# A layernorm, attention and gated feed-forward block on eight cores: scales and biases in one four-row load, biases spread in fp32 and added behind the products, block 7 and 13 of the down weights scaled on VectorE

## The chip, the cores and the metric

The kernel runs on the 8 cores of one Trainium2 chip. Each core gets its own 256 tokens and the whole set of weights, and no core waits for another inside the kernel. The metric is the device time in microseconds (us) of the slowest core. In the names of the profile PE is TensorE, PEld its weight loads, DVE VectorE, ACT ScalarE, POOL GpSimd and SP SyncE, which issues the DMAs.

## The reference

```python
xn = _layernorm(x)                                  # over 512 columns
x = x + attention(xn) + ffn(xn)

# attention, for each token by itself
q = einsum('bse,edh->bsdh', xn, Wq) + bq            # d 16, h 32
k = einsum('bse,edh->bsdh', xn, Wk) + bk            # d 16, h 8, repeated 4 times
v = einsum('bse,edh->bsdh', xn, Wv) + bv
scores = einsum('bsdh,bseh->bsde', q, k) / sqrt(16) # 16 x 16 for each token
out = einsum('bsde,bseh->bsdh', softmax(scores), v)

# feed-forward: 512 -> 1792 -> 512, weights with one scale for each 128 x 128 block
g = xn @ (w1 * w1_scale).T
u = xn @ (w3 * w3_scale).T
y = (silu(g) * u) @ (w2 * w2_scale).T
```

x is 2 x 1024 x 512 fp32, that is 2048 tokens, 256 for each core.

## The kernel before

A core's 256 tokens are two tiles of 128. The feed-forward part is cut into 14 blocks (n = 0 to 13) of 128 hidden columns. Each block has three matrices, gate, up and down, all of 128 x 512. Each engine's order is written out by hand, and the engines meet through semaphores.

Every product is made in three parts, with each factor split into a high part of type fp32r and the rest (`hi` and `lo`): hi x hi, hi x lo and lo x hi. So for each block VectorE scales gate and up (`scale_gate_up`, L628; for the first blocks matrix by matrix, L622), ScalarE makes the high part (`gate_up_hi`, L408), and GpSimd subtracts to get the low part (`gu_lo`, L510). For down, ScalarE scales by four small products (`down_scale`, L423) or VectorE does it in one (`scale_down`, L633, for the blocks in `DN_SCALED_BY_DVE`: 0, 1 and 8), ScalarE makes the high part (`down_hi`, L433) and GpSimd the low part (`down_lo`, L515). TensorE runs `gate_up(n)` (L302, 24 products) and then `down(n - 2)` (L317, 6 products). ScalarE takes the silu of gate (L448) and the high part of the hidden block (L454); VectorE makes the product with up (L640) and the low part (L646). I call the work for one n a step.

The front goes like this. SP issues the loads, the two x tiles first, then the first gate matrix, the first up matrix and the rest. TensorE runs ten matmuls on zeros (`warm`, L216), spreads the row of scales over all partitions by a product with ones (`spread_scales`, L232, fp32), and runs four more. VectorE computes the layernorm, whose last steps are `guess` (L584) and `rstd` (L588), together with ScalarE, which does `centre` (L376), `square_roots` (L371), `copy_scales` (L398) and `normalize`. TensorE then transposes the tokens and starts on block 0.

The biases: GpSimd clears two tiles, ScalarE loads the scales and twice the biases behind that, GpSimd splits the biases into high and low rows (L528, L531). TensorE starts the sums of keys, values and queries with a product of ones and these rows (`spread_biases`, L241), once for each token tile: for tile 0 ahead of `first_gate_up`, for tile 1 in step 3.

In step 3 TensorE computes keys, values and queries of both tiles (`keys_values_queries`, L254, 12 products of 384 columns for a tile). Their query weights are summed on VectorE (`sum_query_weights`, L651), split on ScalarE (L390), and VectorE makes the low part (`query_weights_lo`, L656) behind the scaling of block 4. The results are moved by ScalarE (`move_queries_keys_values`, L439 to L442), and VectorE's attention pieces follow one by one in steps 4 to 12 (`after_step`). ScalarE takes the exponential in step 8 (`EXP_STEP`), and VectorE's scaling of gate and up runs ahead by the table `SCALE_AT`. The last two blocks' down products close the kernel (`last_downs`), VectorE adds them to the tokens (L771, L776), and SP stores.

```python
SCALE_AT = {n: [n + 3] for n in range(4, EXP_STEP)} | {n: [n + 2] for n in range(EXP_STEP + 1, NBLK - 2)}
SPLIT_AT = {n: [n + 2] for n in range(4, NBLK - 2)}
DN_AT = {n: [n - 1] for n in range(4, NBLK - 2)} | {NBLK - 2: [NBLK - 3, NBLK - 2], LAST: [LAST]}
DN_SCALED_BY_DVE = [0, 1, EXP_STEP]
```

Of the kernel before, what the change touches and what calls it, by code (L numbers as in the profile page):

```python
# [5 lines left out]
F32 = mybir.dt.float32  # L6
BF16 = mybir.dt.bfloat16
F32R = mybir.dt.float32r
# [7 lines left out]
WARM_UP, WARM_UP_MORE = 10, 4  # L16
# [3 lines left out]
def fused_block(nc: bass.Bass, x, scales, biases, wq, wkv_all, first_gate, first_up, gu_all, dn_all, out):  # L20
# [14 lines left out]

    BIAS_LO = 32
    BY_MATRIX = 4
    assert TILES == 2 and T <= BANK and DH == P and DH * REP == E == BANK and TILES * 2 * DH <= BANK
    assert NBLK * SCALES <= BANK and NBLK == 14 and biases.shape == (REP, QKV)
# [39 lines left out]
    with ExitStack() as ctx:  # L79
# [6 lines left out]
        def sem(name):  # L86
# [20 lines left out]
        scale_row = sb("scale_row", [P, NBLK * SCALES])  # L107
        bias_raw = sb("bias_raw", [P, QKV])
        bias_parts = sb("bias_parts", [P, QKV], F32R)
# [4 lines left out]
        ones_r = sb("ones_r", [P, P], F32R)  # L114
# [34 lines left out]
        gu_in = [sem(f"gu_in{n}") for n in range(NBLK)]  # L149
        dn_in = [sem(f"dn_in{n}") for n in range(NBLK)]  # L150
        up0_in, scales_in, bias_in, wkv_in, wq_in, stored = (
            sem(s) for s in ("up0_in", "scales_in", "bias_in", "wkv_in", "wq_in", "stored"))

        bias_cleared, warm_up_set, eps_set, ones_set, row_cleared, ident_set, ln_ops, sqrt_done, centred, xn_act_done, xn_dve_done, t_done = (
            sem(s) for s in ("bias_cleared", "warm_up_set", "eps_set", "ones_set", "row_cleared", "ident_set", "ln_ops", "sqrt_done", "centred",
                             "xn_act_done", "xn_dve_done", "t_done"))
        xhi_done, xlo_done, ones_r_set, bias_hi_done, bias_lo_done = (
            sem(s) for s in ("xhi_done", "xlo_done", "ones_r_set", "bias_hi_done", "bias_lo_done"))
# [25 lines left out]
        def _(sp):  # L184
            def load_gate_up(n):
                sp.dma_start(w_raw[:, n, GATE:UP + 1], gu_all[n - 1]).then_inc(gu_in[n], 16)
# [26 lines left out]
        def _(pe):  # L213
# [606 lines left out]
```

## Time and profile before

| | |
|---|---|
| time, median of 3 runs | 86.24 us (86.1 to 86.45) |
| the profiled execution | 85.56 us |
| its span (slowest core, core 6) | 83.7 us |
| spans of the other seven cores | 77.7 to 78.9 us |
| PE busy | 74.4 us, 89% of the span |
| DVE busy | 67.8 us, 81% |
| POOL busy | 58.3 us, 70% |
| ACT busy | 55.5 us, 66% |
| DMA | 13.73 MB, busy up to about 52 us of 83.7 |

The profile follows one execution on its slowest core. Busy shares are averages over stages with different limits, so they are read stage by stage. The profiled execution took 1.86 us more than its span, for what lies around the program, and 0.68 us less than the median of the runs without a profile.

### The profile page before, as it was taken

What the parts mean: (1) busy time and instruction counts of PE and PEld (TensorE: products, weight loads), DVE (VectorE), ACT (ScalarE), POOL (GpSimd) and SP (SyncE); (2) the same over time, 40 slices, a digit from 0 to 9 for tenths busy, and PEclk for the clock granted to TensorE, in tenths of its full rate; (3) what the DMA queues carried; (4) which work ended last, traced back from release to release, by engine and by line L of the source; (5) the groups of instructions that cost most, each with busy time, mean ns of one, the idle gap of its engine ahead of it and who ended that gap; (6) DMA issues with size and microseconds to landing.
All of it is one profiled execution on the core that took longest, in us unless ns stands there. A gap on an engine that the chain in (4) does not pass through costs nothing.

```text
span 83.7 us, 1392 instructions; the slowest of 8 cores (77.7 to 83.7 us)
## 1 busy us (share of the span) xinstructions
PE 74.4 (89%) x476; PEld 65.7 (78%) x476; DVE 67.8 (81%) x86; ACT 55.5 (66%) x124; POOL 58.3 (70%) x45
## 2 busy tenths in 40 slices
PE   3992899999996089999999999999999999999970
PEld 1350799998984089999999898989888889899560
DVE  1098999974999993199999999569699999997470
ACT  0743897977089013387877878799939797999200
POOL 6015297999999806506979797945977989989600
PEclk9999999999999956999999999999999999999999
DMA  0999989999899999999981000000000000000015
GB/s 9 224 234 306 319 180 401 309 321 320 311 355 337 335 368 338 291 286 343 361 294 52 0 0 0 0 0 0 0 8 0 0 0 0 0 0 0 8 56 195
DMA packets 5208, 13.73 MB, mean 164 GB/s; under 512 B 585, under 2 KB 850, under 8 KB 5074
## 3 DMA queue, kind: packets, MB, share of 16 engines
q1 hardware_dynamic: 5184, 13.63, 51.0%
q8 instruction: 4, 0.07, 0.3%
q14 instruction: 2, 0.02, 0.1%
q10 hardware_dynamic: 18, 0.01, 0.1%
HBM read 13.12 MB, written 0.52 MB: 163 GB/s over the span
## 4 chain that ended last, share of the span: by engine, by line
DVE 36%; PE 30%; ACT 13%; issue 9%; DMA 4%; POOL 2%; POOLq 2%; ACTq 0%; DVEq 0%
PE ps_g L302 9%; PE ps_y L317 7%; PE ps_u L302 7%; DVE wqkv_lo L656 7%; DVE w_raw L628 5%; ACT w_raw L423 4%; DVE w_raw L622 4%; DMA acc<-x 4%; PE ps_g L254 3%; DVE wq_sum L651 3%; DVE ps_u L640 2%; POOL dn_lo L515 2%; DVE wq_raw L701 2%; DVE att_out L706 2%; PE ps_kv L254 2%
## 5 line engine op out<-in xcount | busy, mean ns | idle before, releaser
L510 POOL TENSOR_TENSOR gu_lo<-w_raw,gu_hi 128x1024 fp32r<-128x1024 f32 x10 | 24.5, 2448 | 4.8 <-ACT gu_hi L408 4.8
L515 POOL TENSOR_TENSOR dn_lo<-w_raw,dn_hi 128x512 fp32r<-128x512 f32 x14 | 19.0, 1354 | 8.6 <-ACT dn_hi L433 8.6
L408 ACT CAST gu_hi<-w_raw 128x1024 fp32r<-128x1024 f32 x10 | 10.5, 1048 | 6.8 <-DVE w_raw L628 6.8
L423 ACT ACTIVATE w_raw<-w_raw,scale 128x128 f32<-128x128 f32 x44 | 14.1, 398 | 0.0
L628 DVE TENSOR_TENSOR w_raw<-w_raw,ps_scale 128x1024 f32<-128x1024 f32 x10 | 12.1, 1213 | 0.0
L317 PE MATMUL ps_y<-dn_lo,h_hi 128*128 128x512 f32 x26 | 10.2, 393 | 0.1
L317 PE MATMUL ps_y<-dn_hi,h_lo 128*128 128x512 f32 x26 | 10.3, 397 | 0.0
L317 PE MATMUL ps_y<-dn_hi,h_hi 128*128 128x512 f32 x26 | 10.3, 395 | 0.0
L302 PE MATMUL ps_g<-xT_hi,gu_lo 128*128 128x256 f32 x52 | 8.6, 288 | 0.3 <-POOL gu_lo L510 0.2
L433 ACT CAST dn_hi<-w_raw 128x512 fp32r<-128x512 f32 x14 | 8.7, 622 | 0.3
L646 DVE TENSOR_TENSOR h_lo<-ps_u,h_hi 128x256 fp32r<-128x256 f32 x14 | 5.9, 420 | 3.2 <-ACT h_hi L454 3.2
L302 PEld LDWEIGHTS ps_g<-xT_hi,gu_hi 128*128 128x128 f32 x52 | 7.8, 189 | 0.8
L302 PE MATMUL ps_u<-xT_hi,gu_lo 128*128 128x256 f32 x52 | 8.4, 283 | 0.0
L302 PE MATMUL ps_u<-xT_lo,gu_hi 128*128 128x256 f32 x52 | 8.4, 283 | 0.0
L302 PE MATMUL ps_u<-xT_hi,gu_hi 128*128 128x256 f32 x52 | 8.3, 283 | 0.0
L302 PE MATMUL ps_g<-xT_lo,gu_hi 128*128 128x256 f32 x52 | 8.3, 283 | 0.0
L302 PE MATMUL ps_g<-xT_hi,gu_hi 128*128 128x256 f32 x52 | 8.3, 282 | 0.0
L448 ACT ACTIVATE gate<-ps_g 128x256 f32<-128x256 f32 x14 | 5.3, 381 | 4.0 <-PE ps_g L302 4.0
L302 PEld LDWEIGHTS ps_g<-xT_hi,gu_lo 128*128 128x128 f32 x52 | 7.1, 191 | 0.9 <-POOL gu_lo L510 0.8
L302 PEld LDWEIGHTS ps_u<-xT_hi,gu_lo 128*128 128x128 f32 x52 | 7.2, 192 | 0.0
L302 PEld LDWEIGHTS ps_g<-xT_lo,gu_hi 128*128 128x128 f32 x52 | 7.2, 192 | 0.0
L302 PEld LDWEIGHTS ps_u<-xT_lo,gu_hi 128*128 128x128 f32 x52 | 7.2, 192 | 0.0
(124 smaller groups left out, 151.7 us busy)
## 6 DMA issues: line engine op xcount, KB each, us to landing
w_raw<-gu_all SPq DMA_DIRECT2D x13, 512.0 KB, 15.7
w_raw<-dn_all SPq DMA_DIRECT2D x14, 256.0 KB, 15.5
wq_raw<-wq SPq DMA_DIRECT2D x1, 1024.0 KB, 13.2
acc<-x SPq DMA_DIRECT2D x2, 256.0 KB, 3.5
wkv<-wkv_all SPq DMA_DIRECT2D x1, 512.0 KB, 10.5
w_raw<-first_gate SPq DMA_DIRECT2D x1, 256.0 KB, 5.6
w_raw<-first_up SPq DMA_DIRECT2D x1, 256.0 KB, 6.1
out<-acc SPq DMA_DIRECT2D x1, 256.0 KB, 2.0
```

Of the source, the lines that this page charges most:

```text
L254: last = pe.matmul(to, a[:, kb, cols], w[:, kb].rearrange("p m n -> p (m n)"), start=False, stop=(i == len(parts) - 1))
L302: last = pe.matmul(ps_m[:, n % 2, 0:T], w[:, n % GU_RING, m, kb * P:(kb + 1) * P], xt[:, kb, :], start=(i == 0), stop=(i == len(parts) - 1))
L317: last = pe.matmul(to, h[:, t * P:(t + 1) * P], w[:, cols], start=first and i == 0, stop=final and i == 2)
L408: nc.scalar.copy(gu_hi[:, n % GU_RING], w_raw[:, n, GATE:UP + 1]).then_inc(gu_hi_done, 1)
L423: last = nc.scalar.mul(w, w, scale[:, n, s:s + 1])
L433: nc.scalar.copy(dn_hi[:, n % DN_RING], w_raw[:, n, DOWN]).then_inc(dn_hi_done, 1)
L448: nc.scalar.activation(gate[:, n % H_RING], ps_g[:, n % 2, 0:T], ACT.Silu).then_inc(silu_done, 1)
L510: nc.gpsimd.tensor_tensor(gu_lo[:, n % GU_RING], w_raw[:, n, GATE:UP + 1], gu_hi[:, n % GU_RING].bitcast(F32), ALU.subtract).then_inc(gu_l ...
L515: nc.gpsimd.tensor_tensor(dn_lo[:, n % DN_RING], w_raw[:, n, DOWN], dn_hi[:, n % DN_RING].bitcast(F32), ALU.subtract).then_inc(dn_lo_done, 1)
L628: nc.vector.tensor_tensor(w, w, scale_operand(scale_ps[:, n], 0, 2 * KB), ALU.mult).then_inc(gu_scaled, 1)
L646: nc.vector.tensor_tensor(h_lo[:, n % H_RING], ps_u[:, n % 2, 0:T], h_hi[:, n % H_RING].bitcast(F32), ALU.subtract).then_inc(hlo_done, 1)
L656: nc.vector.tensor_tensor(wqkv_lo[:, :, 2], wq_sum[:], wqkv_hi[:, :, 2].bitcast(F32), ALU.subtract).then_inc(wq_lo_done, 1)
```

## The change

All scales and biases come in one array of four rows, by one DMA that ScalarE issues first and without a wait. GpSimd no longer clears or splits anything for them. The scales and the biases are spread by fp32 products with four rows of ones, the biases once, into the memory of tile 0's keys, values and queries; ScalarE copies them from there (`copy_biases`) before the products begin. The products of keys, values and queries start their sums themselves. VectorE adds the biases while it moves the results, in place of ScalarE's copies, in two calls around `scale_gate_up(6)`.

Fourteen matmuls on zeros become eight (six and two). ScalarE's `copy_scales` moves ahead of `centre`. Gate and up of block 1 come by two DMAs in place of one. VectorE scales gate and up of blocks 11, 12 and 13 one step earlier (in steps 8, 9 and 10), and it scales down for blocks 0, 1, 7 and 13, where it was 0, 1 and 8.

```diff
-WARM_UP, WARM_UP_MORE = 10, 4
+WARM_UP, WARM_UP_MORE = 6, 2
-    SCALE_AT = {n: [n + 3] for n in range(4, EXP_STEP)} | {n: [n + 2] for n in range(EXP_STEP + 1, NBLK - 2)}
+    SCALE_AT = {n: [n + 3] for n in range(4, NBLK - 3)}
-    DN_SCALED_BY_DVE = [0, 1, EXP_STEP]
+    DN_SCALE_AT = {EXP_STEP - 1: [EXP_STEP - 1], NBLK - 3: [LAST]}
+    DN_SCALED_BY_DVE = [0, 1, EXP_STEP - 1, LAST]
...
-            sp.dma_start(w_raw[:, 0, GATE], first_gate).then_inc(gu_in[0], 16)
-            sp.dma_start(w_raw[:, 0, UP], first_up).then_inc(up0_in, 16)
-            load_gate_up(1)
+            for n in range(2):
+                sp.dma_start(w_raw[:, n, GATE], gates[n]).then_inc(gu_in[n], 16)
+                sp.dma_start(w_raw[:, n, UP], ups[n]).then_inc(up_in[n], 16)
...
-                pe.wait_ge(scales_in, 16)
+                pe.wait_ge(constants_in, 16)
                 pe.wait_ge(ones_set, 1)
-                pe.matmul(ps_scale[:, 0:NBLK * SCALES], ones[:], scale_row[:], start=True, stop=True
+                pe.matmul(ps_scale[:, 0:NBLK * SCALES], ones[0:REP, :], rows[:, 0:NBLK * SCALES], start=True, stop=True
                           ).then_inc(scale_spread, 1)
...
-            def spread_biases(t):
-                pe.matmul(keys_values_queries_of(t), ones_r[:], bias_parts[:], start=True, stop=False)
+            def spread_biases():
+                pe.matmul(keys_values_queries_of(0), ones[0:REP, :], rows[:, NBLK * SCALES:], start=True, stop=True
+                          ).then_inc(bias_spread, 1)
...
             warm(WARM_UP)
             spread_scales()
+            spread_biases()
             warm(WARM_UP_MORE)
...
-            pe.wait_ge(bias_lo_done, 1)
-            spread_biases(0)
             first_gate_up()
...
                     pe.wait_ge(silu_done, n + 1)
-                    spread_biases(1)
                     keys_values_queries(1)
...
-            def move_queries_keys_values():
-                act.wait_ge(qkv_done, TILES)
...
+            def copy_biases():
+                act.wait_ge(bias_spread, 1)
+                nc.scalar.copy(bias[:], ps_kv[:].rearrange("p t n -> p (t n)")[:, 0:QKV]).then_inc(bias_copied, 1)
...
-            act.wait_ge(row_cleared, 1)
-            act.dma_start(scale_row[0:1, :], scales).then_inc(scales_in, 16)
-            act.wait_ge(bias_cleared, 1)
-            for row in (0, BIAS_LO):
-                act.dma_start(bias_raw[row:row + REP], biases).then_inc(bias_in, 16)
+            act.dma_start(rows[:], constants).then_inc(constants_in, 16)
             act.wait_ge(eps_set, 1)
             nc.scalar.activation(warm[:, 0:1], eps[:], ACT.Sqrt, bias=eps[:])
+            copy_scales()
             centre()
             square_roots()
-            copy_scales()
             normalize()
...
             hidden_hi(2)
+            copy_biases()
             query_weights_hi()
...
             gate_up_hi(5)
-            move_queries_keys_values()
...
-            nc.gpsimd.memset(scale_row[:], 0.0).then_inc(row_cleared, 1)
-            nc.gpsimd.memset(bias_raw[:], 0.0).then_inc(bias_cleared, 1)
...
-            nc.gpsimd.tensor_copy(bias_parts[:], bias_raw[:]).then_inc(bias_hi_done, 1)
...
-            nc.gpsimd.tensor_tensor(low, bias_raw[BIAS_LO:BIAS_LO + REP], low.bitcast(F32), ALU.subtract
-                                    ).then_inc(bias_lo_done, 1)
...
+            def move_queries_keys_values(t):
+                dve.wait_ge(qkv_done, t + 1)
+                of_tile = ps_g[:, 1] if t else ps_kv[:].rearrange("p t n -> p (t n)")
+                nc.vector.tensor_tensor(query[:, t], of_tile[:, 2 * DH:QKV], bias[:, 2 * DH:QKV], ALU.add
+                                        ).then_inc(query_moved, 1)
+                dve.wait_ge(query_moved, t + 1)
+                nc.vector.tensor_tensor(ps_kv[:, t], of_tile[:, 0:2 * DH], bias[:, 0:2 * DH], ALU.add).then_inc(kv_moved, 1)
...
             scale_gate_up(5)
+            move_queries_keys_values(0)
             scale_gate_up(6)
+            move_queries_keys_values(1)
             key_products(0)
...
-                if n == EXP_STEP:
-                    scale_down(n)
+                for b in DN_SCALE_AT.get(n, []):
+                    scale_down(b)
```

## Rows read from the trace of the kernel before

**Rows 1.** The cores: span and mean granted TensorE clock, cores 0 and 6.

```profile
core 0: 78.9 us, clock 1.000
...
core 6: 83.7 us, clock 0.980
```

**Rows 2.** Core 6, timeline of step 3: start, duration, engine, line, [idle before <- releaser].

```profile
23.02 2.44 POOL L550 TENSOR_TENSOR wqkv_lo<-wkv,wqkv_hi 128x1024 fp32r<-128x1024 f32 x1
...
24.04 5.51 DVE L656 TENSOR_TENSOR wqkv_lo<-wq_sum,wqkv_hi 128x512 fp32r<-128x512 f32 x1
24.16 1.05 ACT L408 CAST gu_hi<-w_raw 128x1024 fp32r<-128x1024 f32 x1 [0.22 <-DVE w_raw L628]
...
25.39 2.39 POOL L510 TENSOR_TENSOR gu_lo<-w_raw,gu_hi 128x1024 fp32r<-128x1024 f32 x1
...
27.73 1.27 POOL L515 TENSOR_TENSOR dn_lo<-w_raw,dn_hi 128x512 fp32r<-128x512 f32 x1
...
29.69 1.62 PE L254 MATMUL ps_kv<-wqkv_lo,xT_hi 128*128 128x384 f32 x4 [3.23 <-DVE wqkv_lo L656]
```

**Rows 3.** Core 1, timeline of the same stretch.

```profile
23.62 1.97 DVE L656 TENSOR_TENSOR wqkv_lo<-wq_sum,wqkv_hi 128x512 fp32r<-128x512 f32 x1
```

**Rows 4.** Core 6, timeline: block 7 in step 8, first gate products of steps 10 to 13.

```profile
55.39 1.26 ACT L423 ACTIVATE w_raw<-w_raw,scale 128x128 f32<-128x128 f32 x4
...
57.38 1.29 POOL L515 TENSOR_TENSOR dn_lo<-w_raw,dn_hi 128x512 fp32r<-128x512 f32 x1 [2.10 <-ACT dn_hi L433]
...
59.78 0.64 PE L302 MATMUL ps_g<-xT_hi,gu_hi 128*128 128x256 f32 x4
...
64.49 0.64 PE L302 MATMUL ps_g<-xT_hi,gu_hi 128*128 128x256 f32 x4
...
69.15 0.64 PE L302 MATMUL ps_g<-xT_hi,gu_hi 128*128 128x256 f32 x4
...
73.41 0.64 PE L302 MATMUL ps_g<-xT_hi,gu_hi 128*128 128x256 f32 x4
```

**Rows 5.** Core 6, timeline: the last down products.

```profile
78.59 0.46 PE L317 MATMUL ps_y<-dn_hi,h_lo 128*128 128x512 f32 x1
...
79.19 0.19 PEld L317 LDWEIGHTS ps_y<-dn_lo,h_hi 128*128 128x128 f32 x1 [0.46 <-POOL dn_lo L515]
```

**Rows 6.** Core 6, timeline of the layernorm.

```profile
5.20 0.72 ACT L376 ACTIVATE xn<-acc,less_mean 128x512 f32<-128x512 f32 x1 [1.36 <-DVE less_mean L573]
...
6.49 0.98 POOL L531 TENSOR_TENSOR bias_parts<-bias_raw,bias_parts 4x384 fp32r<-4x384 f32 x1
6.74 0.76 DVE L584 TENSOR_TENSOR guess<-std,inverse 128x2 f32<-128x2 f32 x1
...
7.73 0.16 DVE L588 SCALAR_TENSOR_TENSOR rstd<-newton,guess 128x2 f32<-128x2 f32 x1
```

**Rows 7.** Core 5, timeline: when the biases had landed (GpSimd's first read).

```profile
5.54 0.51 POOL L528 CAST bias_parts<-bias_raw 128x384 fp32r<-128x384 f32 x1 [3.37 <-DMA bias_raw<-biases]
```

**Rows 8.** Core 4, timeline: the same read.

```profile
7.00 0.54 POOL L528 CAST bias_parts<-bias_raw 128x384 fp32r<-128x384 f32 x1 [4.82 <-DMA bias_raw<-biases]
```

**Rows 9.** Core 6, timeline: warm-up matmuls and the issue of the biases' loads.

```profile
1.26 4.45 PE L216 MATMUL ps_g<-warm_up 128*128 128x512 bf16 x10 [1.26 <-DVE warm_up L729]
...
1.61 0.60 ACTq L460 DMA_DIRECT2D bias_raw<-biases  x2
```

**Rows 10.** Core 1, timeline: the copy of the scales behind their spread.

```profile
6.30 0.30 ACT L398 COPY scale<-ps_scale 128x168 f32<-128x168 f32 x1 [0.48 <-PE ps_scale L232]
```

**Rows 11.** Core 6, timeline: TensorE's first gate products, behind tile 0's bias product.

```profile
9.88 0.90 PE L268 MATMUL ps_g<-xT_hi,gu_hi 128*128 128x256 f32 x4 [0.15 <-ACT xT_hi L394]
```

**Rows 12.** The page's DMA issues: what, queue, count, KB each, median us to landing.

```profile
w_raw<-gu_all SPq DMA_DIRECT2D x13, 512.0 KB, 15.7
```

**Rows 13.** Core 6, the chain that ended last, tile 1's bias product: start, us, what.

```profile
31.31 0.32 PE ps_g L241
```

**Rows 14.** Core 6, timeline: ScalarE before the query weights' high part.

```profile
23.03 0.62 ACT L390 CAST wqkv_hi<-wq_sum 128x512 fp32r<-128x512 f32 x1 [2.68 <-DVE wq_sum L651]
```

More of the change, by code:

```diff
@@ L15, with fused_block @@
 EPS = 1e-5
-WARM_UP, WARM_UP_MORE = 10, 4
+WARM_UP, WARM_UP_MORE = 6, 2
 GATE, UP, DOWN = 0, 1, 2
-def fused_block(nc: bass.Bass, x, scales, biases, wq, wkv_all, first_gate, first_up, gu_all, dn_all, out):
+def fused_block(nc: bass.Bass, x, constants, wq, wkv_all, gates, ups, gu_all, dn_all, out):
     T, E = x.shape
@@ L106, in fused_block @@
         wqkv_lo = sb("wqkv_lo", [P, KB, 3, DH], F32R)
-        scale_row = sb("scale_row", [P, NBLK * SCALES])
-        bias_raw = sb("bias_raw", [P, QKV])
-        bias_parts = sb("bias_parts", [P, QKV], F32R)
+        rows = sb("rows", [REP, NBLK * SCALES + QKV])
+        bias = sb("bias", [P, QKV])
         scale = sb("scale", [P, NBLK, SCALES])
@@ L149, in fused_block @@
         gu_in = [sem(f"gu_in{n}") for n in range(NBLK)]
+        up_in = [sem(f"up_in{n}") for n in range(2)]
         dn_in = [sem(f"dn_in{n}") for n in range(NBLK)]
[L151 to L155, printed above, removed]
+        constants_in, wkv_in, wq_in, stored = (
+            sem(s) for s in ("constants_in", "wkv_in", "wq_in", "stored"))
+        warm_up_set, eps_set, ones_set, ident_set, ln_ops, sqrt_done, centred, xn_act_done, xn_dve_done, t_done = (
+            sem(s) for s in ("warm_up_set", "eps_set", "ones_set", "ident_set", "ln_ops", "sqrt_done", "centred",
                              "xn_act_done", "xn_dve_done", "t_done"))
-        xhi_done, xlo_done, ones_r_set, bias_hi_done, bias_lo_done = (
-            sem(s) for s in ("xhi_done", "xlo_done", "ones_r_set", "bias_hi_done", "bias_lo_done"))
+        xhi_done, xlo_done, bias_spread, bias_copied = (
+            sem(s) for s in ("xhi_done", "xlo_done", "bias_spread", "bias_copied"))
         scale_spread, scale_copied = (sem(s) for s in ("scale_spread", "scale_copied"))
@@ L185, in load_gate_up @@
             def load_gate_up(n):
-                sp.dma_start(w_raw[:, n, GATE:UP + 1], gu_all[n - 1]).then_inc(gu_in[n], 16)
+                sp.dma_start(w_raw[:, n, GATE:UP + 1], gu_all[n - 2]).then_inc(gu_in[n], 16)
             def load_down(n):
@@ L248, in keys_values_queries @@
                     if i == 0:
+                        if t == 0:
+                            pe.wait_ge(bias_copied, 1)
                         pe.wait_ge(wkv_hi_done, 1)
@@ L253, in keys_values_queries @@
                         pe.wait_ge(wq_lo_done, 1)
-                    last = pe.matmul(to, a[:, kb, cols], w[:, kb].rearrange("p m n -> p (m n)"), start=False,
+                    last = pe.matmul(to, a[:, kb, cols], w[:, kb].rearrange("p m n -> p (m n)"), start=i == 0,
                                      stop=(i == len(parts) - 1))
@@ L616, in scale_matrix @@
             def scale_matrix(n, m):
-                if m == GATE:
+                if m == UP and n < len(up_in):
+                    dve.wait_ge(up_in[n], 16)
+                else:
                     dve.wait_ge(gu_in[n], 16)
```

34 lines of the change are left out of this document (9 added, 25 removed).

## The prediction

> **What bounds the kernel now.** I read the spans of the cores first. Seven cores end within 1.2 us of each other, and core 6, which sets the time, ends about 5 us behind core 0 [rows 1]. So the first question is what core 6 does that the others don't. The chain that ended last names it at once: its largest single piece is one VectorE instruction, L656, and the timeline of step 3 shows it beside GpSimd [rows 2]. L656 subtracts one tile in SBUF from another. It starts at 24.04, while GpSimd works on L550, and it ends at 29.55: after L550, after L510 and after L515, some 0.55 us behind the end of the last of them. On core 1 the same instruction starts in the same place and takes 1.97 us, so there it goes behind L550 alone [rows 3]. The other six cores look like core 1 (none took longer). So L656 waits for GpSimd's instruction to end, and on core 6 it let two more go first. TensorE sat idle for 3.23 us there, and its first products after that, four in 1.62 us, ran at the lower of its two clocks [rows 2].
>
> The Trainium skill, "SBUF — State Buffer", section "Who interferes with whom", has this pair: a VectorE instruction with two inputs in SBUF contends with a GpSimd instruction that reads SBUF, and the second to issue blocks until the first finishes. Core 1 agrees; core 6 doesn't, since L510 and L515 began after L656 and still ran first. By the rule no core would lose the 5 us; what that would give is rival A.
>
> Apart from that stall TensorE is the bound. From step 4 on its steps take 4.26 us, as from 69.15 to 73.41, except two: step 10 takes 4.71 and step 11 takes 4.66 [rows 4]. There GpSimd's low parts come late, because ScalarE, after the exponential, first scales block 7's down weights (four products in 1.26 us) and only then makes their high part: GpSimd waited 2.10 us for it [rows 4]. The last wait is at the end, for block 13's low part [rows 5]. In the front the layernorm sets the start, and in it `guess` takes 0.76 us, until GpSimd's L531 ends [rows 6].
>
> **The front: +0.4 us.** The sums go by the profiled execution, 85.56 us on core 6. Without GpSimd's work on the biases `guess` should take about as long as `rstd`, 0.16 instead of 0.76 [rows 6]: a gain of 0.6, the most there is, as the x tiles' landing stays. Against it, ScalarE now can't centre before the scales have landed, been spread and copied. When the four rows land, the trace doesn't show. The biases were issued at 1.61 [rows 9] over 0.60 us and read at 5.54 on the first core and 7.00 on the last [rows 7, 8]: 3.3 to 4.8 us from the end of the issue. The new load needn't wait for a clearing; I put its issue at 0.8, which makes 4.1 to 5.6. I take 4.4, near the early end, since only the x tiles are issued beside it. From there I estimate 1.1 for the spread (the tenth warm-up ended at 5.71 [rows 9] and core 1's copy began at 6.30 [rows 10], which with a weight load in front is 0.6 to 1.2), 0.30 for the copy [rows 10], 0.72 for centring [rows 6], as much as the copy for the square root, 0.56 for `guess` to `rstd` without the wait (7.89 less 6.74 less 0.6) [rows 6] and 0.1 for the hand-overs: `rstd` ends 3.08 us after the landing, at 7.48 instead of 7.89. That is 0.4 gained; the ends are 0.6 gained and, for a landing at 5.6, 0.8 lost.
>
> The warm-up: six matmuls at 0.45 us apiece [rows 9] end at 3.9, then the spread of the scales (1.1), that of the biases (by 384 columns to 168, 1.4 to 2.7) and two more matmuls keep TensorE busy from 4.4 to 7.8 or 9.1. The transposes can start about 8.1, so the long end would cost 1.0; I take the middle, and nothing. Before, the scales' spread and four more matmuls followed the ten, and the first four products took 0.90 us with a wait among them [rows 11], less than the 1.3 that half the clock would make of 0.64 [rows 4]. I count on the higher clock again, and cost this at nothing, with 2.8 us as the other end: block 0's 24 products are two thirds of the columns of a step of 4.26 us [rows 4], and at the lower clock they would take that much longer. Nothing excludes that end; it is a case of its own below. The extra DMA for block 1 is one more issue on SP's queue, ahead of all later loads, but these land some 15 us after their issue [rows 12], so the transfers limit them and not the issues: nothing.
>
> **The biases: +0.32 us.** Two products leave TensorE. Tile 0's lay under a wait: the first gate products behind it still waited 0.15 us for ScalarE's tokens [rows 11], so it gives nothing. Tile 1's is on the path, 0.32 us on core 6 [rows 13], half of it where the clock is up. `copy_biases` reads 384 columns on ScalarE where ScalarE otherwise waits 2.68 us for the sum of the query weights [rows 14]; 384 columns should take between one and three times the 0.30 that 168 take [rows 10], and are covered. If that cover were gone, L390 and all behind it would be late by as much. VectorE's two moves wait for TensorE; behind the first stands `scale_gate_up(6)`, needed in step 4 only, behind the second `key_products(0)`, which waited for the same results before. They are two adds for each tile, no longer together than 2 us by L656 without its wait (0.55 for 512 columns), ScalarE's three copies fall away, and VectorE waits idle before the attention now: nothing, and if that idle time were gone, the attention would start late by their length.
>
> **Steps 8 to 11: +0.85 us.** ScalarE's four scalings of block 7 leave step 8 (1.26 us [rows 4]), so block 7's high part, then GpSimd's L515 and L510, come that much earlier. The gap that they open in step 10 is 4.71 less 4.26, 0.45 us [rows 4]. Block 8's scalings come back to ScalarE in step 9, where it also reloads its silu table; but it enters that step 1.26 us earlier, and VectorE has scaled block 11 by then, so I find GpSimd's low part of block 11 about 1.1 us earlier than now, 0.2 us ahead of need. Step 11 then gives its 0.40 [rows 4]. VectorE gets one scaling of a down block in step 7, behind the scores that the exponential waits for, and in step 8 a gate and up block for a down block, where nothing but the attention is behind it. Bounds: 0 (rival C) to 0.85; I take 0.85.
>
> **The end: +0.37 us.** Block 13's scaling leaves ScalarE's last step; VectorE does it in step 11, which loses one `scale_gate_up` in return. The low part's weight load comes at 79.19; the product before it began at 78.59 and the next would follow after 0.23, at 78.82 [rows 5]. These 0.37 go. What is late next is GpSimd itself, behind block 12, by my count half a us before need.
>
> **The sum:** 0.4 + 0.32 + 0.85 + 0.37 = 1.94, so 85.56 becomes 83.62 under the profiler. The runs without it stood 0.68 higher (86.24): **84.3 us**. This holds L656's wait as it is: nothing in the order of VectorE, ScalarE or GpSimd around it changes. ScalarE's high part of block 4 ends at 25.21 [rows 2], 0.25 before L550 ends, so L510 stands ready when L656 could go, as before; all three move with the front.
>
> **Rivals.** *A: no core loses at L656.* For it: only one core of eight did, so a slight shift between the engines may be enough; if the query weights' landing came to hold VectorE back by over 0.25 us, L510 would no longer be ready. Against it: the three timed runs lie within 0.35 us of each other and near the profiled one, so some core lost in each. Its time: core 0's 78.9 plus 1.86 around it, less 1.94, plus 0.16 for the bias product at the higher clock, plus 0.68: 79.7 us. *B: the four rows land late.* Place: ScalarE's wait in front of `centre`. `rstd` ends 3.08 us behind the landing, so the front loses from 4.81 on, and the kernel is slower than before once the landing is 1.54 later still, past 6.35. At 7.00, the latest that the biases were read [rows 8], it is 86.9 us. For it: that reading; against: the new load is issued 0.8 us sooner. *C: the delay moves on.* Block 8's scaling in step 9 takes back what block 7's gave: 85.15 us. *D: the clock stays low through block 0:* 84.3 and 2.8, 87.1 us. *That the change does nothing:* the removed work is on the path at two ends [rows 5, 6], so I give it no chance of its own.
>
> **How the numbers follow.** Forecast 0.50 (83.8 to 85.5 with the ends of the front and half of step 10's gap), A 0.28, C 0.10, B 0.08, D 0.04. Below 79.0 and above 85.5 lie B, D and a little of A and of the forecast's edge, some 2 in 10, so the range is 79.0 to 85.5. A measurement can tell about 0.5% from no change here. Faster: the first three, less 0.03 for the edge, 0.85. Slower: D and over half of B, 0.09. Same: 0.06.
>
> **What would show it.** `guess` at 0.16 to 0.2 us; `rstd` ending near 7.5 on the slowest core; steps 10 and 11 at 4.26; no wait for block 13's low part; one core with L656 at some 5.5 us. I am wrong if no core has such an L656 (A), if ScalarE's copy of the scales starts past 6.4 (B), if steps 10 and 11 together still take over 8.9 us (C), or if four of block 0's products take twice the 0.64 us that they take later [rows 4] (D).

## The result, and the profile of the kernel after

The kernel after took **87.37 us** (median of 4 runs, 87.21 to 87.53), the kernel before 86.25 beside it (86.1 to 86.45): a ratio of 1.0133 with a 95% interval of 1.0097 to 1.0168. The forecast was 84.3 us and faster. It is 1.1 us slower, outside the range. (Of the last two runs below medians stand without a ratio, since one die of that chip ran at a lower clock than the other in all of them.)

The view of the cores, read first again. Columns: span, mean granted TensorE clock.

```profile
core 0: 83.8 us, clock 0.855
core 1: 85.5 us, clock 0.853
...
core 3: 85.7 us, clock 0.813
```

Against [rows 1] two things are new. No core stands 5 us behind the others, and in this execution no core has the clock of 1.00 that nearly all had before: the means are 0.81 to 0.86. The windows of core 3, the slowest, show where. The columns are the stretch, its length, busy time of PE, PEld, DVE, ACT and POOL (with instruction counts), granted clock, DMA share and GB/s.

```profile
7.00:10.00 3.00, 2.11 (x9) 1.86 (x10) 2.89 (x8) 1.63 (x4) 0.73 (x1) 0.59 0.97 294
10.00:14.50 4.50, 4.50 (x21) 4.21 (x21) 3.99 (x7) 3.79 (x9) 3.08 (x4) 0.51 0.92 279
14.50:18.00 3.50, 3.50 (x31) 3.50 (x31) 2.79 (x6) 3.17 (x8) 3.50 (x3) 1.00 1.07 359
18.00:50.00 32.00, 32.00 (x200) 30.63 (x200) 25.11 (x30) 20.05 (x46) 24.59 (x15) 0.81 0.81 268
50.00:82.00 32.00, 32.00 (x197) 29.93 (x196) 26.83 (x32) 22.94 (x49) 23.06 (x13) 0.81 0.00 1
```

There are two separate losses of clock. From 7.6 to 14.4 us TensorE has its lower level, 1.2 GHz (0.50), and does only 21 products in 4.5 us; then it has 1.00 for under 4 us, and from 18 us to the end it has 0.81 of its upper level, 2.4 GHz. In the second stretch PE is busy without a break, in both windows. The timeline of the same core shows the first loss product by product, and what the change's other parts did (TensorE, ScalarE's copy of the scales, the layernorm):

```profile
1.26 2.74 PE L215 MATMUL ps_g<-warm_up 128*128 128x512 bf16 x6 [1.26 <-DVE warm_up L718]
...
3.93 0.64 PE L231 MATMUL ps_scale<-rows,ones 4*128 4x168 f32 x2
4.41 0.80 PE L240 MATMUL ps_kv<-rows,ones 4*128 4x384 f32 x2
4.61 0.30 ACT L398 COPY scale<-ps_scale 128x168 f32<-128x168 f32 x1 [1.67 <-PE ps_scale L231]
...
5.15 0.60 PE L215 MATMUL ps_g<-warm_up 128*128 128x512 bf16 x2
...
6.74 0.16 DVE L564 TENSOR_TENSOR guess<-std,inverse 128x2 f32<-128x2 f32 x1
...
7.13 0.16 DVE L568 SCALAR_TENSOR_TENSOR rstd<-newton,guess 128x2 f32<-128x2 f32 x1
...
7.89 1.08 PE L225 MATMUL ps_y<-ident,xn 128*128 128x128 f32 x4 [2.13 <-DVE xn L574]
...
9.74 1.56 PE L270 MATMUL ps_g<-xT_hi,gu_hi 128*128 128x256 f32 x4
...
11.10 1.05 PE L270 MATMUL ps_u<-xT_hi,gu_hi 128*128 128x256 f32 x4
...
14.94 0.64 PE L304 MATMUL ps_g<-xT_hi,gu_hi 128*128 128x256 f32 x4
...
51.14 0.70 PE L304 MATMUL ps_g<-xT_hi,gu_hi 128*128 128x256 f32 x4
...
60.69 0.70 PE L304 MATMUL ps_g<-xT_hi,gu_hi 128*128 128x256 f32 x4
...
65.46 0.70 PE L304 MATMUL ps_g<-xT_hi,gu_hi 128*128 128x256 f32 x4
...
70.24 0.70 PE L304 MATMUL ps_g<-xT_hi,gu_hi 128*128 128x256 f32 x4
...
75.01 0.70 PE L304 MATMUL ps_g<-xT_hi,gu_hi 128*128 128x256 f32 x4
...
82.83 0.30 PE L319 MATMUL ps_scale<-dn_lo,h_hi 128*128 128x256 f32 x1
```

`guess` and `rstd` came as forecast, 0.16 us and an end at 7.29 [rows 6]. But the warm-up's work is over at 5.75, TensorE then has nothing to do for 2.13 us, and the transposes and block 0 run at half speed: the first four gate products take 1.56 where they took 0.90 [rows 11], the next four 1.05 where four take 0.64 [rows 4]. Core 1, the second slowest, comes to the same by another way:

```profile
6.07 1.03 PE L215 MATMUL ps_g<-warm_up 128*128 128x512 bf16 x2
8.14 1.09 PE L225 MATMUL ps_y<-ident,xn 128*128 128x128 f32 x4 [1.04 <-DVE xn L574]
```

Its warm-up's work lasts to 7.10, and the transposes still run at the lower level: there the clock had not risen yet, and did only at 13.7. So it is on five of the eight cores, with rises at 9.4 to 13.7 us; on cores 3, 4 and 6 the clock rose at 4.0 to 4.3 and fell at 7.4 to 7.8. (Ahead of the first change that a core records, the views give its clock as 1.00 whatever the level; there the level is read from the durations of products.)

Block 1 starts at 14.94 on core 3; in the profiled run of before it started at 12.23 to 13.39 on the eight cores, in this one at 12.79 to 14.94, and the three cores that start last (3, 1 and 7, at 14.35 or later) are the three that end last. From step 4 on every step takes 4.77 us, as steps 10, 11 and 12 from 60.69 to 65.46, 70.24 and 75.01, where it was 4.26 and, in steps 10 and 11, 4.71 and 4.66 [rows 4]. L635, the line that was L656, took 0.68 to 1.89 us on the eight cores; none lost 5 us [rows 2, 3].

### The profile page after: what moved, and what is told of

It reads as the page before. It is cut to its first block, busy times and chain, and to the rows that moved or that the text cites. A ratio compares the mean times of both kernels' runs of the same rounds, so it can differ in the third digit from the quotient of the medians.

```text
span 85.7 us, 1372 instructions; the slowest of 8 cores (83.7 to 85.7 us)
## 1 busy us (share of the span) xinstructions
PE 79.7 (93%) x470; PEld 72.6 (85%) x470; DVE 65.4 (76%) x91; ACT 54.5 (64%) x118; POOL 55.7 (65%) x40
## 4 chain that ended last, share of the span: by engine, by line
PE 88%; DVE 4%; DMA 4%; issue 1%; DVEq 0%
PE ps_u L304 24%; PE ps_g L304 24%; PE ps_y L319 24%; DMA acc<-x 4%; PE ps_kv L256 3%; PE ps_g L256 3%; PE ps_g L270 2%; PE ps_y L225 1%; PE ps_g L285 1%; PE ps_u L270 1%; PE ps_g L276 1%; PE ps_u L225 1%; PE ps_scale L319 1%; PE ps_kv L319 1%; PE ps_u L285 1%; DVE stats L549 1%
## 5 line engine op out<-in xcount | busy, mean ns | idle before, releaser
L423 ACT ACTIVATE w_raw<-w_raw,scale 128x128 f32<-128x128 f32 x40 | 12.9, 402 | 0.0
L319 PE MATMUL ps_y<-dn_hi,h_lo 128*128 128x512 f32 x26 | 11.3, 434 | 0.0
L319 PE MATMUL ps_y<-dn_hi,h_hi 128*128 128x512 f32 x26 | 11.3, 434 | 0.0
L319 PE MATMUL ps_y<-dn_lo,h_hi 128*128 128x512 f32 x26 | 11.2, 432 | 0.0
L619 DVE TENSOR_TENSOR ps_u<-gate,ps_u 128x256 f32<-128x256 f32 x14 | 5.9, 424 | 5.3 <-PE ps_u L304 4.5
L304 PEld LDWEIGHTS ps_g<-xT_hi,gu_hi 128*128 128x128 f32 x52 | 8.8, 214 | 0.9
L304 PE MATMUL ps_u<-xT_hi,gu_hi 128*128 128x256 f32 x52 | 9.1, 302 | 0.0
L304 PEld LDWEIGHTS ps_g<-xT_hi,gu_lo 128*128 128x128 f32 x52 | 8.0, 218 | 0.0
L304 PEld LDWEIGHTS ps_u<-xT_hi,gu_hi 128*128 128x128 f32 x52 | 8.0, 218 | 0.0
L304 PEld LDWEIGHTS ps_u<-xT_lo,gu_hi 128*128 128x128 f32 x52 | 8.0, 218 | 0.0
```

Source lines behind the costliest of these rows:

```text
L304: last = pe.matmul(ps_m[:, n % 2, 0:T], w[:, n % GU_RING, m, kb * P:(kb + 1) * P], xt[:, kb, :], start=(i == 0), stop=(i == len(parts) - 1))
L319: last = pe.matmul(to, h[:, t * P:(t + 1) * P], w[:, cols], start=first and i == 0, stop=final and i == 2)
L423: last = nc.scalar.mul(w, w, scale[:, n, s:s + 1])
L619: nc.vector.tensor_tensor(up, gate[:, n % H_RING], up, ALU.mult).then_inc(prod_done, 1)
```

## The experiments

The theory behind them: the shorter warm-up costs 1.5 us and more on the slowest cores; and with a TensorE step of 4.77 us the waits that the rest of the change removes are covered anyway. The rivals: the front doesn't matter; the rest of the change gains nothing at any clock; the low clock in the front is chance. The expectations' absolute times of the first set start from the 86.25 us above. The chips that these runs got gave the kernel before 84.0 to 84.3 us, and the last of them 86.6, so I compare within each set.

**The kernel before once more**, unchanged, twice, the second time as the other half of a pair.

> The kernel before, unchanged, to see whether its profiled execution (clock at 1.00, one core held up for 5 us by L656) is like its others. Theory (the limit on the clock is common to both kernels): most of its runs have mean granted clocks of 0.83 to 0.86 on nearly all cores, spans of 83 to 85 us, a granted clock of 0.81 from about 18 us on, and no core with an L656 of 5 us. Rival 1 (only the change brings the lower clock): clocks at 0.98 to 1.00 in all runs, seven cores at 78 to 79 us and one near 84, held up by L656.

> The kernel before, unchanged, with its own profile, as the other half of the pair with the two below. Theory: the granted clock falls to 0.81 at 16 to 19 us. If it is back at 1.00 by 55 us, the time is 83.9 to 84.4; if it stays at 0.81, about 86.2, with every step from 4 on at 4.77 us or more.

Measured: 84.27 us beside 84.23 (ratio 1.0002, 0.997 to 1.0035), and 83.91 beside 84.19 (0.9969, 0.9919 to 1.0019). Spans of 81.3 to 82.5 us, clocks 0.93 to 0.95, and no instruction L656 above 1.88 us. Two windows of core 5 of the first of these (columns as above):

```profile
18.00:48.00 30.00, 30.00 (x186) 28.68 (x186) 23.73 (x23) 19.30 (x46) 24.21 (x14) 0.81 0.84 283
49.00:79.00 30.00, 29.43 (x198) 26.36 (x197) 27.32 (x31) 23.32 (x53) 22.95 (x13) 1.00 0.01 1
```

So 0.81 comes to the kernel before as well, and the profiled execution that the prediction was made against, with 1.00 throughout and one core held up, was not like the others with a trace. On these chips, though, the clock is back at 1.00 for good at 47 to 54 us. So the theory was wrong here about how long the 0.81 lasts, and rival 1, that only the change brings the lower clock, was wrong too.

**The warm-up**: of before in after, of after in before, and ten matmuls behind the spreads.

```diff
-WARM_UP, WARM_UP_MORE = 6, 2      # kernel after
+WARM_UP, WARM_UP_MORE = 10, 4
...
-WARM_UP, WARM_UP_MORE = 10, 4     # kernel before
+WARM_UP, WARM_UP_MORE = 6, 2
...
-WARM_UP, WARM_UP_MORE = 6, 2      # kernel after
+WARM_UP, WARM_UP_MORE = 6, 10
```

> The kernel after with the warm-up of before, 10 and 4 zero matmuls instead of 6 and 2. Theory (the shorter warm-up leaves TensorE at the lower clock through the transposes and block 0, 1.5 to 2.7 us on the slowest cores): block 1's gate and up products start at 12.2 to 13.3 us on all cores, as before, and the time falls by 1 to 2 us, to 85.4 to 86.4. Rival 2 (the front's clock is not what costs; the lower granted clock after 18 us is): same as the kernel after, 87.0 to 87.6, whatever the warm-up.

> The kernel before with the change's warm-up alone, 6 and 2 instead of 10 and 4. Theory: TensorE is at the lower clock in the front on more cores, the start of block 1 moves by 1 us or more on the slowest, and the time rises by 1 to 2 us, to 87.2 to 88.2. Rival 2: no change, 86.0 to 86.5.

> The kernel after with 6 zero matmuls ahead of the spreads and 10 behind them, so that TensorE works up to the transposes and the scales are not spread later. Theory: TensorE is at the higher clock when the transposes come, block 1 starts at 12 to 13 us on all cores, and the time is 85.0 to 86.2. If the ten last past the normalised tiles (8.1 us), the transposes are late by that, up to 1 us, and the time is nearer 87. Rival 2: as the kernel after, 87.0 to 87.6.

Measured against 84.23 us: before with 6 and 2 took 85.69 us, ratio **1.0182** (1.0148 to 1.0216), so the two numbers alone cost 1.5 us. Core 1 of that kernel, the slowest:

```profile
8.63 1.09 PE L226 MATMUL ps_y<-ident,xn 128*128 128x128 f32 x4 [3.38 <-DVE xn L594]
...
11.85 1.05 PE L268 MATMUL ps_u<-xT_hi,gu_hi 128*128 128x256 f32 x4
```

That is the picture of after: idle, then transposes and products at the lower level. After with 10 and 4 took 84.15 us, 0.9971 (0.9935 to 1.0006). The gain of 1 to 2 us that I expected was over the kernel after, and it didn't come: by the runs told next, on the same chip, the kernel after itself takes 0.9923 of before. Seven of its cores span 79.8 to 80.9 us, 1.0 to 1.9 less than the same cores of before, but core 4 takes 82.4: its fourteen matmuls and two fp32 spreads ran at the lower level throughout, until 9.5 us, and block 1 started there at 15.35. With 6 and 10 it was 84.42, 1.0016 (0.9985 to 1.0046): the ten last past the normalised tiles where the clock rises late, and the transposes start at 9.5 to 10.3 on six cores. More matmuls alone are not the remedy.

**The kernel after once more**, twice.

> The kernel after, unchanged, beside the three below. Theory (the shorter warm-up costs 1.5 to 2 us, the rest of the change gains 1 to 1.5): 1 to 2% slower than the kernel before; block 1 starts at 13.5 to 15 us on the slowest cores, and from there to the end it takes 1 us less than before at the same granted clock. Rival 2 (the rest of the change gains nothing): the stretch from block 1's start to the last down product is as long as before.

> The kernel after, unchanged. Theory: if the granted clock is back at 1.00 by 50 us, 0.5 to 1% faster than before (the tables gain 1.4 us, the front loses up to 1.5 to 2 us on the slowest core, and the clock is back earlier); if it stays at 0.81, 1 to 1.5% slower. Rival (the sign has another cause): the sign is not that which the clock says.

Measured: 83.53 us, **0.9923** (0.9887 to 0.9958), and 83.09, **0.9853** (0.9758 to 0.9948). Faster here, against the 1 to 2% slower that I expected of the first: the slow front is the same (block 1 at 12.7 to 14.8 us), but the rest gains more than it loses: from the start of block 1 to the end the cores take 66.8 to 67.6 us, where those of before take 68.5 to 69.8. So the sign hangs on something else than the front.

**The scaling tables of before**, all else as in after; once with the biases' spread moved behind block 0 and 10 and 4 matmuls (compared with that kernel, told further down, at 83.76 us), once in the kernel after itself (compared with the 83.09 just told).

```diff
-    SCALE_AT = {n: [n + 3] for n in range(4, NBLK - 3)}
+    SCALE_AT = {n: [n + 3] for n in range(4, EXP_STEP)} | {n: [n + 2] for n in range(EXP_STEP + 1, NBLK - 2)}
-    DN_SCALE_AT = {EXP_STEP - 1: [EXP_STEP - 1], NBLK - 3: [LAST]}
-    DN_SCALED_BY_DVE = [0, 1, EXP_STEP - 1, LAST]
+    DN_SCALE_AT = {EXP_STEP: [EXP_STEP]}
+    DN_SCALED_BY_DVE = [0, 1, EXP_STEP]
```

> The kernel of the second run of this set with the scaling tables of before: ScalarE scales blocks 7 and 13, VectorE block 8 and the gate and up block 11 in step 9. It undoes the third part of the change alone. Theory: at the granted clock of 1.00 from step 9 on it costs 0.45 to 0.85 us in steps 10 and 11 and 0.4 to 0.5 us at the end, 0.9 to 1.3 us in all; where the granted clock is 0.81 there as well, ScalarE and GpSimd have 0.5 us more for each step, and it costs 0.2 us or less up to block 13, and 0.3 to 0.5 at the end. Rival 2: nothing at either clock.

> The kernel after with the scaling tables of before alone undone. Theory: if the clock is back at 1.00 by 50 us, 1.2 to 1.5 us slower than the kernel after; if it stays at 0.81, within 0.4 us of it. Rival: the same difference in both.

Measured: 85.15 us, 1.0107 of before (1.007 to 1.0145), 1.39 us above its pair; and 84.67 us, 1.005 (0.9999 to 1.0101), 1.58 us above its. Core 3 of the kernel with the old tables, in which the clock is at 1.00 from 48.4 us on:

```profile
58.85 0.64 PE L304 MATMUL ps_g<-xT_hi,gu_hi 128*128 128x256 f32 x4
...
60.17 0.74 PE L304 MATMUL ps_g<-xT_hi,gu_lo 128*128 128x256 f32 x4 [0.21 <-POOL gu_lo L501]
...
63.57 0.64 PE L304 MATMUL ps_g<-xT_hi,gu_hi 128*128 128x256 f32 x4
...
64.83 0.74 PE L304 MATMUL ps_g<-xT_hi,gu_lo 128*128 128x256 f32 x4 [0.16 <-POOL gu_lo L501]
...
68.24 0.64 PE L304 MATMUL ps_g<-xT_hi,gu_hi 128*128 128x256 f32 x4
...
77.67 0.44 PE L319 MATMUL ps_y<-dn_hi,h_lo 128*128 128x512 f32 x1
78.25 0.50 PE L319 MATMUL ps_y<-dn_lo,h_hi 128*128 128x512 f32 x1
```

And the same places in its pair, the kernel after:

```profile
58.94 0.64 PE L304 MATMUL ps_g<-xT_hi,gu_hi 128*128 128x256 f32 x4
...
63.20 0.64 PE L304 MATMUL ps_g<-xT_hi,gu_hi 128*128 128x256 f32 x4
...
67.46 0.64 PE L304 MATMUL ps_g<-xT_hi,gu_hi 128*128 128x256 f32 x4
...
76.89 0.39 PE L319 MATMUL ps_y<-dn_hi,h_lo 128*128 128x512 f32 x1
77.11 0.39 PE L319 MATMUL ps_y<-dn_lo,h_hi 128*128 128x512 f32 x1
```

Steps 10 and 11 are 4.72 and 4.67 us with the old tables and 4.26 both with the new, and the low part's product follows after 0.58 and after 0.22. At a clock of 1.00 the tables do all that the prediction said.

**Longer steps.** The clock can't be set, but a step can be made as long as 0.81 makes it, by repeats that the next product overwrites. First both tables (with the biases' spread late), then before and after themselves.

```diff
+                        for _again in range(2 if i == 0 and n >= EXP_STEP else 0):
+                            pe.matmul(ps_m[:, n % 2, 0:T], w[:, n % GU_RING, m, kb * P:(kb + 1) * P], xt[:, kb, :],
+                                      start=True, stop=True)
                         last = pe.matmul(ps_m[:, n % 2, 0:T], w[:, n % GU_RING, m, kb * P:(kb + 1) * P], xt[:, kb, :],
```

> The kernel after with 10 and 4 zero matmuls and the biases' spread behind block 0, and with the first gate and the first up product of blocks 8 to 13 made three times (the repeats are overwritten, so nothing else changes). At the granted clock of 1.00 that makes a step some 0.48 us longer, as long as one is at 0.81 (4.77 against 4.26). Without the repeats this kernel took 83.76 us. Theory and rival: 6 x 0.48 = 2.9 us more, 86.6 us.

> The same repeats with the scaling tables of before (85.15 us without them; the tables of the change were worth 1.4 us there). Theory (what the tables gain is slack of ScalarE and GpSimd, which a longer step of TensorE covers, whether the clock or more work makes it long): within 0.4 us of the run with the tables of after, 86.6 to 87.0 us. Rival (the tables gain the same whatever the step): 1.2 to 1.5 us above it, 87.8 to 88.1.

Measured: 86.54 us (1.0304, 1.0256 to 1.0352) and 86.67 us (1.0316, 1.0269 to 1.0364), 0.13 apart where the same two kernels without the repeats were 1.39 apart. On core 7 of the second TensorE is busy for all of the 32 us from 50 to 82, at a clock of 1.00. So what the tables gain at 1.00 is covered under a longer step.

> The kernel before, with the first gate and the first up product of blocks 8 to 13 made three times (the repeats are overwritten). Theory (its waits in steps 10 and 11 and at the end are filled by the longer steps): 6 x 0.48 = 2.9 us more work, but only some 1.3 to 1.6 us more time than before, 85.2 to 85.8 us. Rival (the waits stay): 2.9 us more, 86.8 to 87.1.

> The kernel after, with the same repeats. It has no waits there, so all 2.9 us show: 85.9 to 86.5. Theory: 0.5 to 1.2 us slower than the run above, the sign of the result, since only the loss in the front is left. Rival: 0.8 to 1.5% faster than the run above, as without the repeats.

Measured: medians of 89.89 (89.62 to 91.41, and one at 124.1) and 90.19 us (89.65 to 90.62), beside 86.64 for the kernel before (86.35 to 87.64, and one at 120.63). The gain of after is gone, as the theory has it; that it is slower by 0.3 us is within the spread, less than the 0.5 to 1.2 expected. The chip was another: on one of its dies, which sets the time, the clock stays at 0.81 up to the last products, as on both dies in the profiled run of the result. So the low clock and the repeats both make the steps long here, and this pair doesn't tell which of them took the gain. Core 7 of before with the repeats, a window and four places of its timeline:

```profile
18.00:84.00 66.00, 66.00 (x410) 62.50 (x409) 51.22 (x54) 44.31 (x100) 46.94 (x28) 0.81 0.39 129
```

```profile
13.24 0.52 PE L305 MATMUL ps_g<-xT_hi,gu_hi 128*128 128x256 f32 x3
...
50.01 0.43 PE L303 MATMUL ps_g<-xT_hi,gu_hi 128*128 128x256 f32 x2
...
76.55 0.43 PE L303 MATMUL ps_g<-xT_hi,gu_hi 128*128 128x256 f32 x2
...
84.90 0.30 PE L320 MATMUL ps_scale<-dn_lo,h_hi 128*128 128x256 f32 x1
```

TensorE never idles in the 66 us. My expectation of 85.2 to 85.8 us took the other chip's waits for granted; here 3.25 us were added, which is what six steps lengthened by 0.54 (5.31 less 4.77) make. So the kernel before, at 0.81, had next to no wait left in those steps. On that die, from the start of block 1 to the end, the cores take 74.6 to 74.7 us in before and 74.0 to 74.1 in after: 0.6 apart, against 1.5 (medians of 68.6 and 67.1) for the unchanged kernels on the chips where the clock goes back to 1.00.

**Why the clock doesn't rise.** The biases' spread moved out of the front, and then the four rows padded to 128, with 10 and 4 matmuls.

```diff
             spread_scales()
-            spread_biases()
...
             first_gate_up()
+            spread_biases()
...
-        rows = sb("rows", [REP, NBLK * SCALES + QKV])
+        rows = sb("rows", [P, NBLK * SCALES + QKV])     # second run; GpSimd clears it ahead of the load
-                pe.matmul(ps_scale[:, 0:NBLK * SCALES], ones[0:REP, :], rows[:, 0:NBLK * SCALES], start=True, stop=True
+                pe.matmul(ps_scale[:, 0:NBLK * SCALES], ones[:], rows[:, 0:NBLK * SCALES], start=True, stop=True
```

> The kernel after with 10 and 4 zero matmuls and with the two fp32 products that spread the biases moved behind block 0's products (nothing reads them before step 3). In the run with 10 and 4 alone, one core of eight still had the lower clock up to 13.4 us and ended 1.5 to 2.6 us behind the others. Theory (the fp32 products keep the clock from rising there, as they take 1.3 us at the lower clock between the warm-up's two parts): the clock is up by 7.5 us on all cores, as before, block 1 starts at 12.3 to 13.6 us everywhere, and the time is 1 to 1.5 us under before. Rival 3 (it is chance and not the spread): one core or more stays low, and the time is as before within 0.5%.

> The kernel after with 10 and 4 zero matmuls and the biases' spread behind block 0 (83.76 us; its clock was still low at 8 us on three of eight cores), and with the four rows padded with zeros to 128, so that the spread contracts 128 rows as before and not 4. In the four-row runs the spread of the scales began 0.56 us behind the last zero matmul and took 0.86 us at the lower clock, in the kernel before it followed after 0.42 and took 0.56. Theory (the four-row products leave gaps and little work in TensorE, and the clock doesn't rise over them): with 128 rows the clock is up by 7.3 us on all cores, block 1 starts at 13.5 to 14.3 everywhere (up to 15.1 with four rows), and the time falls by 0.5 to 0.9 us, to 82.9 to 83.3. Rival (it is chance): two to four cores stay low to 10 us, the time stays at 83.7 to 83.9.

Measured: 83.76 us (0.9928, 0.9902 to 0.9954) and **82.83 us** (0.9856, 0.9811 to 0.9901). The first kernel still has three cores that stay low to 10.2 us or more and one that falls back, so the biases' spread isn't the cause, and where it went it costs 0.9 us (block 1 starts 4.26 us behind block 0's first product on core 0, 3.35 on core 0 of the kernel with 10 and 4 alone). With 128 rows all eight are up by 7.0 us and block 1 starts at 12.8 to 13.7. Core 4 of the first, then core 1 of the second:

```profile
5.63 0.92 PE L231 MATMUL ps_scale<-rows,ones 4*128 4x168 f32 x2
6.49 1.89 PE L215 MATMUL ps_g<-warm_up 128*128 128x512 bf16 x4
8.88 1.09 PE L225 MATMUL ps_y<-ident,xn 128*128 128x128 f32 x4 [0.51 <-DVE xn L574]
```

```profile
5.50 0.76 PE L231 MATMUL ps_scale<-rows,ones 128*128 128x168 f32 x2
6.06 1.47 PE L215 MATMUL ps_g<-warm_up 128*128 128x512 bf16 x4
8.58 0.63 PE L225 MATMUL ps_y<-ident,xn 128*128 128x128 f32 x4 [1.05 <-DVE xn L576]
```

From the start of the spread to the next matmul it takes 0.86 us from four rows and 0.56 from 128, and it starts 0.13 later. The two ran in different sets; by their ratios to before the padding is worth 0.7%, 0.6 us. Whether those gaps or the idle rows keep the clock down, the runs don't separate. Chance, the other rival, has the counts against it: with ten matmuls and a spread from 128 rows the clock was up by 7.2 us on all 56 cores of seven traces; with ten matmuls and four rows 14 of the 48 cores of six traces had it at 9.9 us or later.

**ScalarE's order, and the best version.** The front's order of before, first alone (with the four-row spread), then with padded rows, both spreads in the front, and 10 and 3 matmuls.

```diff
-            copy_scales()
             centre()
             square_roots()
+            copy_scales()
             normalize()
```

> The kernel of the run above with ScalarE's order of before in the front: centre, square roots, then the copy of the scales. In the run with 10 and 4 ScalarE waited 3.45 us for the spread scales and centred at 6.59; before, with a spread as late, it centred at 4.94. Theory: rstd ends 0.5 to 1 us earlier than with the copy first wherever ten matmuls delay the spread, the transposes start at 7.2 to 7.8, and the time falls by 0.3 to 0.8 us more. Rival: the clock rises later than the transposes then, and the gain goes, 0.

> A version that should beat both: all of the change, with rows padded to 128, both spreads in the front behind ten zero matmuls, three more behind them, and ScalarE's order of before (centre, square roots, copy of the scales). Theory: TensorE works without a gap up to 7.2 us or more, the clock is up by then on all cores, the transposes start at 7.3 to 8.0, block 1 at 12.2 to 12.8, and the time is 82.0 to 82.8, 1.8 to 2.7% under before. Rival: the last of the warm-up work ends at 8 to 8.5 on cores whose clock rises late, and the time is 83.0 to 83.5.

> The best version (all of the change, rows padded to 128, 10 and 3 zero matmuls, centre first) again. Theory: with the clock back at 1.00, 82.0 us, 2.3% under before; with 0.81 to the end its front still is early, so 0.7 to 1.3 us under before.

Measured: the order alone 83.45 us (0.9872, 0.9826 to 0.9918), 0.31 less than without it. The transposes come 0.7 us earlier (7.25 to 8.18), and block 1 starts 0.6 us earlier on the slowest core (14.43 against 15.00); half the cores meet the transposes at the lower level or fall to it there, in either order. Why no more than 0.31 is left was not followed, and the two intervals overlap. The best version: **82.01 us, 0.9769** (0.9729 to 0.9809), and again 81.90, 0.9701 (0.9599 to 0.9803). Core 4 of the first, whose clock rises late:

```profile
5.50 0.77 PE L231 MATMUL ps_scale<-rows,ones 128*128 128x168 f32 x2
6.06 1.33 PE L240 MATMUL ps_kv<-rows,ones 128*128 128x384 f32 x2
7.23 0.81 PE L215 MATMUL ps_g<-warm_up 128*128 128x512 bf16 x3
7.88 0.60 PE L225 MATMUL ps_y<-ident,xn 128*128 128x128 f32 x4
```

On this core TensorE has no gap from 1.26 us to the transposes; these run at the higher level on all eight, whose spans are 79.6 to 80.2 us. It beats both kernels where the clock goes back to 1.00; where it stays at 0.81, it was not run.

## Why the prediction was wrong

Two steps failed. **"I count on the higher clock again, and cost this at nothing"** is the one that took the front's gain and more. The range of that term reached 2.8 us, but the case got a chance of 4 in 100. It came out: on the slowest core block 1 starts 1.70 us later than on core 7 of before with the repeats (14.94 and 13.24), and the two warm-up numbers alone cost 1.5 us. What I had read as cover, the two fp32 spreads and two matmuls that "keep TensorE busy", took 1.8 us on core 3 (3.93 to 5.75), not 3.4 or more: they began earlier than I had it, and the clock was up at 4.2 already. Then TensorE was idle for 2.13 us, and the clock fell within that time. Idle time of that length doesn't always bring it down: in the second run of the kernel before, core 5 was idle for 2.37 us in the same place (6.10 to 8.46) and kept 1.00. And on five of the eight cores the cover did last, from 3.93 to 7.10, nearly as forecast, and the clock had not risen by then. So what failed is not only the length of the cover but the step from a busy TensorE to the higher clock; what the runs show in its place is that with ten matmuls and a spread from 128 rows the clock was up in time on every core, that the two warm-up numbers alone cost 1.5 us, and that the change took away both the matmuls and the 128 rows.

**"The sums go by the profiled execution"** is the other, and the sign needed both: with the clock back at 1.00 the kernel after was 0.8 to 1.5% faster in spite of its front. That execution was the only one of its kind among those with a trace: a clock of 1.00 but for core 6 in and behind its stall, and that core held up by L656. Its 85.56 us lay near the median by accident. A hold-up of 5 us at 1.00 and no hold-up at 0.81 come to nearly the same time, and "the three timed runs lie near the profiled one, so some core lost in each" took the one for the other. The steps of 4.26 us, on which the waits were measured, were 4.77 in the runs that count, and the waits then lay under TensorE's work. The 0.81 and the steps of before in the result's own runs were not recorded; that they were so is worked out, by adding up from first products. That the kernel before took 86.64 us on the chip with a die at 0.81 to the end, and 86.25 here, speaks for it too. Before at 0.81 is core 7 above less the repeats (0.54 for each block, which supposes that no wait comes back without them; the 3.25 us that six of them added say so):

| stretch | before | after, core 3 | difference |
|---|---|---|---|
| start of block 1 | 13.24 | 14.94 | +1.70 |
| block 1 to block 8 | 36.77 | 36.20 | -0.57 |
| block 8 to block 13 | 26.54 - 2.70 = 23.84 | 23.87 | +0.03 |
| block 13 to the last product | 8.35 - 0.54 = 7.81 | 7.82 | +0.01 |

The sum is +1.17 us; measured were 87.37 less 86.25, 1.12. Two cores of two chips agree so closely in part by luck.

Term by term:

- **The front, +0.4.** The parts held: `guess` 0.16, `rstd` at 7.29 (7.48 forecast), the four rows landed by 3.93 (4.4 assumed; the text had added a time from the end of an issue to 0.8, where the new issue only begins, and it ended at 1.32). The gain was real, and the clock took more: block 1 starts 1.70 us later all the same.
- **The biases, +0.32.** 0.20 measured: step 3 takes 9.70 us in before and 9.50 in after at 0.81. The 0.32 was a product at the lower level, as the text said. ScalarE's `copy_biases` took 0.49 us under a wait of 2.30, covered as forecast. Of the 0.57 above, 0.31 more are step 1 (3.19 to 2.88): most of it is waiting for GpSimd's low part, which the late front fills, and the rest is the clock of 0.81, which began within this step in before and behind it in after. Neither is a gain of the change.
- **Steps 8 to 11, +0.85**, and **the end, +0.37.** At 1.00: 0.87 (4.72 and 4.67 to 4.26) and 0.36 between those two products, and 1.39 and 1.58 us in all, more than forecast. In steps as long as 0.81 makes them: 0.13 in the pair lengthened by repeats, and nothing in the table.
- **L656.** Rival A's condition came true in every execution with a trace but the first; in all of them the line took 0.68 to 1.93 us. The Trainium skill, "SBUF — State Buffer", section "Who interferes with whom", agrees with all of these and not with that one. Its price was near, too: in one timed run of after a core that kept the clock of 1.00 spanned 76.9 us, where core 0's 78.9 less 1.94 plus 0.16 makes 77.1. Only the clock that it rested on wasn't there.
- **Rival B** didn't happen (the copy of the scales started at 4.61), nor **C** (steps 9 to 11 take 4.26 each with the new tables at 1.00); its sign, steps 10 and 11 over 8.9 us together, did show in the result (9.55, from 60.69 to 70.24), but from the clock, so it was no sign of C alone. **D** did, by its own sign: four of block 0's products took 1.05 to 1.56. That its 87.1 us is near the 87.37 measured is an accident, as it was added to the wrong base.

The level of 0.81 is told by the Trainium skill, "TensorE: Matmul & The Clock Gate", section "Seeing it yourself", which has a limiter that takes a die to 13/16 under dense matmuls and holds it there while the load lasts. The value agrees (0.81 in every trace but the first). That it holds doesn't: in the sixteen runs ahead of the last two it went back to 1.00 at 46 to 55 us with TensorE as busy as before (core 5 above: 30.00 us of 30 and 29.43 of 30). Weighing that page against the 1.00 of the one profile would have made "the steps are 4.77 us" a rival.

## What to carry to other kernels

A profile of one execution is a sample: before a sum is made against it, its clock must be that of the timed runs, and a time that agrees by accident proves nothing. A wait that is taken from TensorE's path is worth its length only at the clock at which it was seen; at a lower one the same wait can be covered. Warm-up work is a term like any other: at which clock the real work then starts is read from a trace, on every core, and here fewer matmuls and a small contraction in place of a full one were enough to change it.

## What the runs showed of the hardware that was not expected

- The same kernel before spans 81 to 83 us on two chips and 84 to 85 on a die of a third in most executions. A granted clock of 0.81 starts at 15 to 21 us in every trace but the first; it ends for good at 46 to 55 us on the two chips, on the third at 75 to 76 on one die (with 1.00 between, from 51 to 60 or so) and past 85 on the other.
- Six and two zero matmuls in place of ten and four cost the kernel before 1.5 us of 84.2, as transposes and products of block 0 then run at 1.2 GHz (1.09 and 1.05 us for four).
- Spreading 168 fp32 columns from 4 rows took 0.86 us between two bf16 matmuls, from 128 rows 0.56, and the padding alone made the kernel 0.7% faster by the ratios to before of two sets (0.9928 and 0.9856).
- The clock rose at 3.9 to 7.2 us on all 56 cores of the seven traces with ten matmuls and a spread from 128 rows; with six matmuls or with four rows some cores first got it at 8.7 to 13.9 us.
